# A Mamba and mixture-of-experts layer: input waits, weight split, first tile's banks and head orders changed

**Profile.** How to read it: one execution, slowest core, us unless ns; L and a number is a source line. 1 busy time by engine, 2 the same in 40 slices (tenths; PEclk the granted TensorE clock), 3 DMA queues, 4 the chain that set the end, 5 groups by cost and what they waited for, 6 DMA issues and landing times. The chain is left out here.

```text
span 1586.9 us, 30634 instructions
## 1 busy us (share of the span) xinstructions
PE 1469.3 (93%) x9216; PEld 1212.7 (76%) x9216; DVE 1434.7 (90%) x2884; ACT 1211.2 (76%) x1789; POOL 848.9 (53%) x510
## 2 busy tenths in 40 slices
PE   3265699999999999999999999999999999999998
PEld 1134488978888887978888887878888888889887
DVE  0698999999999999999999999999999999999443
ACT  3655688888888888888888888988888888865332
POOL 1758573846556364665546375665737474661000
PEclk9566899999999999999999999999999999999999
DMA  4232111211112121201212121111302111110000
GB/s 151 72 102 67 55 61 42 85 44 43 45 42 87 41 87 41 73 15 46 80 41 87 41 85 32 53 44 41 93 27 93 61 49 51 48 37 14 1 8 7
DMA packets 50455, 86.91 MB, mean 55 GB/s; under 512 B 4647, under 2 KB 32804, under 8 KB 50340
## 3 DMA queue, kind: packets, MB, share of 16 engines
q1 hardware_dynamic: 49540, 82.52, 16.0%
q10 hardware_dynamic: 800, 3.14, 0.5%
HBM read 80.93 MB, written 4.72 MB: 54 GB/s over the span
## 5 line engine op out<-in xcount | busy, mean ns | idle before, releaser
L608 POOL TENSOR_TENSOR hb<-soft,bbc 128x1024 f32<-128x1024 f32 x256 | 620.2, 2444 | 229.5 <-PE turn L990 196.7
L1043 PEld LDWEIGHTS eo_bank<-w_sb,gated 128*128 128x128 f32 x3840 | 468.3, 192 | 36.4 <-issue 13.1
L1043 PE MATMUL eo_bank<-w_sb,gated 128*128 128x128 f32 x3840 | 488.6, 276 | 3.5 <-DVE o L895 1.6
L819 DVE SCALAR_TENSOR_TENSOR acc<-turn,c_sb,acc 128x256 f32<-128x256 f32 x960 | 405.1, 476 | 6.0 <-PE turn L990 4.5
L663 ACT ACT_TABLE_LOAD x297 | 381.1, 1283 | 5.2
L990 PE MATMUL turn<-ident,hb 128*128 128x128 f32 x2048 | 310.1, 282 | 54.9 <-DVE hb L807 25.5
L990 PEld LDWEIGHTS turn<-ident,hb 128*128 128x128 f32 x2048 | 250.6, 145 | 114.3 <-DVE hb L807 48.1
L748 ACT ACTIVATE s<-h 128x512 f32<-128x512 f32 x384 | 221.8, 597 | 146.6 <-PE h L1029 135.9
L807 DVE TENSOR_TENSOR_SCAN hb<-decay,hb 128x512 f32<-128x512 f32 x256 | 321.1, 1283 | 6.6 <-issue 6.6
L807 DVE TENSOR_TENSOR_SCAN hb<-decay_bank,hb 128x512 f32<-128x512 f32 x256 | 311.4, 1216 | 12.8 <-POOL hb L608 9.5
L883 DVE TENSOR_TENSOR gated<-h,s 128x512 f32<-128x512 f32 x384 | 255.9, 681 | 44.2 <-PE h L1029 34.7
(11 more groups left out here) (87 smaller groups left out, 1411.1 us busy)
## 6 DMA issues: line engine op xcount, KB each, us to landing
bbc<-b_rows SPq DMA_DIRECT2D x128, 512.0 KB, 5.2
x_in<-x_dram SPq DMA_DIRECT2D x16, 256.0 KB, 2.9
x_cur<-x_dram SPq DMA_DIRECT2D x16, 256.0 KB, 3.8
out_dram<-o SPq DMA_DIRECT2D x16, 256.0 KB, 2.4
gated<-w_all_dram ACTq DMA_DIRECT2D x1, 1534.5 KB, 10.4
hb<-w_all_dram ACTq DMA_DIRECT2D x1, 1534.5 KB, 13.8
w_sb<-w_all_dram SPq DMA_DIRECT2D x5, 192.0 KB
b_rows<-cbT SPq DMA_DIRECT2D x16, 32.0 KB, 1.6
```

Source lines behind the costliest of these rows:

```text
L608: pool.tensor_tensor(hb[:, arg % HB_RING, :, :], du[:, h, :].unsqueeze(1).broadcast_to((P, GN, TOK)), bbc[:, r, :].rearrange("p (n t) -> p ...
L819: dve.scalar_tensor_tensor(acc[:, blk, :], turn_bank[pair][:, i * DI:(i + 1) * DI], c_sb[:, blk, n:n + 1], acc[:, blk, :], ALU.mult, ALU.add)\
L1043: mm = pe.matmul(eo_bank[:, blk * P:(blk + 1) * P], gated[:, k % GATED_RING, blk * P:(blk + 1) * P], w3_sb[:, pair, :], start=(n == 0), st ...
```

**Old kernel.**

| what | value |
|---|---|
| median of three runs | 1590.1 us (1587.66 to 1590.45) |
| the profiled execution's own time | 1588.72 us |
| its span in the trace | 1586.9 us |
| TensorE products busy | 1469.3 us (93%) |
| VectorE busy | 1434.7 us (90%) |
| ScalarE busy | 1211.2 us (76%) |
| GpSimd busy | 848.9 us (53%) |

**Task.**

```python
x = x + attn(layernorm(x), ...)   # x: (32, 256, 128) f32
x = x + ffn(layernorm(x), ...)

def attn(x, W_in, W_delta, b_delta, W_B, W_C, A_log, D_param, W_out):   # d_inner 256, 16 states
    u, res = split(x @ W_in)
    u = silu(u)
    delta = softplus(u @ W_delta + b_delta)
    Bm, Cm = u @ W_B, u @ W_C
    A = -exp(A_log)
    # per step t of 256:
    h = exp(d_t[..., None] * A) * h + d_t[..., None] * B_t[:, None, :] * u_t[..., None]
    y_t = einsum('bdn,bn->bd', h, C_t)
    return ((y + u * D_param) * silu(res)) @ W_out

def ffn(x, ...):                  # 8 experts and a shared one, hidden size 341, top 4
    gate = x @ Wg.T + routing_bias
    weights = softmax over the 4 largest, 0 elsewhere
    out = swiglu(x, Ws1, Ws2, Ws3)
    return out + sum_e weights[e] * swiglu(x, W1[e], W2[e], W3[e])
```

**Patch.** Of the ten small inputs w_in and a_log get semaphores of their own and are loaded first; the other eight are awaited only where tile 0's bt, dz and ud steps use them. ScalarE takes the exponential of a_log before it starts the weights' loads. VectorE does both halves of the weight split, right after tile 0's first statistics. The products wi and dz of tile 0 go to the experts' banks h_0, h_1, h_2 and eo. TensorE runs small filler products before tile 0's xT, wi and bt. The head and tail lists of all engines are replaced; the loop lists are the same.

```diff
+FILLERS = {("xT", 0): 16, ("wi", 0): 4, ("bt", 0): 3}
 (SP_HEAD)
-0:load_x.0 0:b_out.0 0:bbc.0.1.2 0:load_cur.0 1:load_x.0 0:bbc.3 2:load_x.0 0:bbc.4.5.6.7 1:b_out.0
+0:load_x.0 0:b_out.0 1:load_x.0 0:load_cur.0 0:bbc.0.1.2 2:load_x.0 0:bbc.3.4.5.6.7 1:b_out.0 1:bbc.0.1.2
...
 (PE_HEAD)
-0:xT.0 0:wi.0.1 0:bt.0 0:dz.0.1 0:turn.0 0:ct.0 0:turn.1.2 0:wi_res.0.1 0:turn.3.4.5.6 1:xT.0 0:turn.7.8 1:wi.0
+0:xT.0 0:wi.0.1 0:bt.0 0:dz.0.1 0:ct.0 0:turn.0.1.2 0:wi_res.0 0:turn.3.4 0:wi_res.1 0:turn.5.6.7 1:xT.0
...
 (DVE_HEAD)
-0:ln.0 1:ln.0 0:scan0.0 0:scan1.0 2:ln.0 0:scan0.1 0:scan1.1 0:c.0 0:scan0.2 0:scan1.2 0:sum.2 0:scan0.3 0:sum.3
+0:ln.0 0:scan0.0 0:scan1.0 0:scan0.1 1:ln.0 0:c.0 0:scan1.1 0:scan0.2 0:sum.2 2:ln.0 0:scan0.3 0:scan1.2 0:sum.3
...
 (POOL_HEAD)
-0:rstd.0 1:rstd.0 0:delta.0 0:du.0 0:dbu.0.1.2.3.4.5.6.7.8.9.10.11.12.13.14.15 2:rstd.0 1:delta.0 1:du.0
+0:rstd.0 0:delta.0 0:du.0 0:dbu.0.1.2.3.4.5 1:rstd.0 0:dbu.6.7.8.9.10.11.12.13.14.15 2:rstd.0 1:delta.0 1:du.0
...
+        FIRST_BANK = {("wi", 0): h_bank[0], ("wi", 1): h_bank[1], ("dz", 0): h_bank[2], ("dz", 1): eo_bank,
+                      ("zb", 0): h_bank[2], ("zb", 1): eo_bank}
+
+        def bank_of(turn, step, arg):
+            return FIRST_BANK.get((step, arg), side) if first(turn) else side
...
-        SMALL = 10
+        SMALL = 8
...
+                sp_eng.dma_start(w_in_sb[:, :], w_in).then_inc(w_in_in, 16)
+                sp_eng.dma_start(a_sb[:, :, :], a_log.rearrange("(k p) n -> p k n", p=P)).then_inc(a_in, 16)
...
 (ScalarE)
-                    if first(turn) and (step, arg) in (("wi", 1), ("soft", 0)):
-                        cut_hi(step == "soft")
...
             act.preload_act_table_set(EXP_TABLE)
+            act.wait_ge(a_in, 16)
+            act.activation(a_sb[:, :, :], a_sb[:, :, :], ACT.Exp).then_inc(a_exped, 1)
             act.wait_ge(blank, 2)
             for dst, src, landed in ((stage_in, w1_all, w1_in), (stage2_in, w2_all, w2_in)):
                 act.dma_start(dst, src.rearrange("p (g c) -> p g c", g=GROUPS)).then_inc(landed, 16)
-            act.wait_ge(small_in, 16 * SMALL)
-            act.activation(a_sb[:, :, :], a_sb[:, :, :], ACT.Exp).then_inc(a_exped, 1)
...
 (VectorE)
-            def cut_lo(second):
-                dve.wait_ge(w_hi, 2 if second else 1)
-                hi, lo = (w2h, w2l) if second else (w1h, w1l)
-                dve.tensor_tensor(lo[:, :], stage2 if second else stage, hi[:, :].bitcast(F32), ALU.subtract).then_inc(w_lo, 1)
+            def split(whole, landed, hi, lo, nth):
+                dve.wait_ge(landed, 16)
+                dve.tensor_copy(hi[:, :], whole).then_inc(w_hi, 1)
+                dve.wait_ge(w_hi, nth)
+                dve.tensor_tensor(lo[:, :], whole, hi[:, :].bitcast(F32), ALU.subtract).then_inc(w_lo, 1)
...
                     if first(turn) and step == "ln":
                         dve.wait_ge(a_exped, 1)
                         dve.tensor_scalar(a_sb[:, :, :], a_sb[:, :, :], -1.0, None, ALU.mult).then_inc(a_ready, 1)
-                    if first(turn) and step == "c":
-                        cut_lo(False)
-                        cut_lo(True)
+                        split(stage, w1_in, w1h, w1l, 1)
+                        split(stage2, w2_in, w2h, w2l, 2)
...
 (TensorE)
+            def stay_busy(times):
+                for _ in range(times):
+                    pe.matmul(turn_bank[0][:, 0:P], ident[:, :], ident[:, :], start=True, stop=True)
...
+                    own_bank = first(turn) and (step, arg) in FIRST_BANK
+                    if first(turn):
+                        stay_busy(FILLERS.get((step, arg), 0))
...
                         pe.wait_ge(wi_ready, count(turn, NH, NH))
-                        side_free(last)
+                        if first(turn):
+                            pe.wait_ge(small_in, 16 * SMALL)
+                        if not own_bank:
+                            side_free(last)
...
             pe.wait_ge(consts, CONSTS)
-            pe.wait_ge(small_in, 16 * SMALL)
```

More of the change, by code:

```diff
@@ L109 @@
+3:wo.0 2:h2.6 2:w3.4 4:turn.4.5 2:h1.7 2:w3.5 2:h2.7 2:h1.8 2:w3.6 2:h2.8 2:w3.7 2:h2.9
 """
@@ L157 @@
+15:w3.11 15:h1.13.14 15:w3.12.13.14 15:h2.14 15:w3.15 15:h1.15.16 15:h2.15.16 15:w3.16 15:h1.17.18 15:w3.17.18
+15:h2.17 15:w3.19 15:h2.18.19 15:w3.20 15:h1.19.20 15:w3.21.22.23 15:h1.21 15:h2.20.21 15:w3.24.25 15:h1.22
+15:w3.26.27 15:h2.22 15:h1.23 15:w3.28.29.30.31 15:h2.23 15:w3.32.33.34.35
 """
 ACT_HEAD = """
-0:xn.0 0:xT.0 0:wi.0.1 0:bt.0 0:zb.0.1 0:soft.0 1:xn.0 0:decay1.0.1 0:ud.0 0:decay0.0 0:decay1.2.3.4
-0:decay0.1.2 0:first.0.1 0:ud.1 0:decay0.3 0:wi_res.0 0:decay0.4 0:decay1.5.6 0:decay0.5 0:decay1.7.8.9
@@ L181 @@
-2:silu.14.15 5:wi.0 3:x1n.0 2:silu.16.17 4:decay0.10 4:decay1.12.13
+0:xn.0 0:xT.0 0:wi.0.1 0:ud.0 0:bt.0 0:zb.0.1 0:soft.0 0:decay0.0 0:decay1.0 0:decay0.1
+0:decay1.1.2.3.4.5 0:ud.1 0:first.0 0:decay0.2 0:decay1.6 0:first.1 0:decay0.3 0:decay1.7 1:xn.0 0:decay0.4 0:wi_res.0
+0:decay1.8 0:decay0.5.6 0:wi_res.1 0:decay1.9 1:xT.0 0:decay0.7.8 0:decay1.10 0:decay0.9.10 0:decay1.11.12
+0:decay0.11 1:wi.0.1 0:decay1.13.14 1:bt.0 0:decay0.12.13.14 0:decay1.15 0:decay0.15 1:zb.0.1 1:soft.0
+1:decay1.0.1 1:decay0.0.1.2 2:xn.0 1:decay1.2 1:decay0.3.4 1:decay1.3.4.5.6 1:first.0 1:decay1.7.8 1:decay0.5
@@ new lines @@
+1:first.1 1:decay0.6 1:ud.0.1 1:decay1.9.10.11 1:decay0.7 1:wi_res.0.1 1:decay1.12.13 2:xT.0 1:decay1.14
+1:decay0.8.9.10 2:wi.0.1 1:decay0.11 1:decay1.15 1:decay0.12 2:bt.0 1:decay0.13.14 0:x1n.0 1:decay0.15 2:zb.0
+3:xn.0 2:zb.1 2:soft.0 0:x1T.0 0:xh.0 2:decay1.0 0:silu.0.1 2:decay0.0 2:decay1.1.2 2:decay0.1 0:silu.2.3
+2:decay1.3 2:decay0.2 0:silu.4 2:first.0.1 0:silu.5.6 2:decay0.3 0:gate_exp.0 2:decay1.4.5.6 2:decay0.4
+0:silu.7.8 2:decay0.5 2:ud.0 2:decay1.7.8.9 2:decay0.6 0:silu.9.10.11 2:wi_res.0.1 0:silu.12.13 2:decay0.7
@@ new lines @@
+3:xT.0 2:decay1.10.11 2:decay0.8 2:decay1.12 2:ud.1 2:decay1.13 2:decay0.9 0:silu.14.15.16 4:xn.0 0:silu.17
+3:wi.0 2:decay0.10 1:x1n.0 2:decay0.11 3:wi.1 0:silu.18 2:decay0.12 3:bt.0 0:silu.19.20 2:decay0.13.14
+2:decay1.14.15 2:decay0.15 3:zb.0 0:silu.21.22 3:zb.1 3:soft.0 1:x1T.0 1:xh.0 0:silu.23 0:weigh.0 1:silu.0.1
+3:decay0.0 3:decay1.0.1 3:decay0.1 1:silu.2 0:weigh.1 1:silu.3.4 3:decay0.2 3:decay1.2 3:first.0.1 3:decay1.3
+3:decay0.3 3:decay1.4 1:silu.5.6 3:decay1.5 3:decay0.4 3:decay1.6.7.8 1:gate_exp.0 3:decay0.5 1:silu.7.8
@@ new lines @@
+3:decay0.6 3:decay1.9.10 1:silu.9 3:wi_res.0 1:silu.10.11 3:wi_res.1 3:decay0.7 4:xT.0 3:ud.0 3:decay1.11
+1:silu.12.13 3:decay0.8 3:decay1.12.13 3:ud.1 3:decay0.9.10 1:silu.14.15.16 4:wi.0.1 1:silu.17.18 3:decay0.11
+3:decay1.14.15 4:bt.0 3:decay0.12.13 1:silu.19.20 3:decay0.14 2:x1n.0 3:decay0.15 4:zb.0 1:silu.21.22 4:zb.1
+4:soft.0 1:silu.23 2:x1T.0 2:xh.0 5:xn.0 1:weigh.0 2:silu.0.1 4:decay1.0 4:decay0.0 4:decay1.1.2 4:decay0.1
+2:silu.2.3 1:weigh.1 2:silu.4 4:decay0.2 4:decay1.3 4:first.0.1 4:decay0.3 2:silu.5.6 4:decay0.4 4:decay1.4.5
@@ L182 @@
+4:decay0.5 2:gate_exp.0 4:decay1.6 2:silu.7.8 4:decay1.7 4:decay0.6 4:decay1.8.9 4:wi_res.0 2:silu.9 4:wi_res.1
+2:silu.10 4:ud.0 2:silu.11 4:decay0.7 4:ud.1 2:silu.12.13 5:xT.0 4:decay1.10 4:decay0.8 4:decay1.11 4:decay0.9
+2:silu.14.15 3:x1n.0 5:wi.0 2:silu.16.17 4:decay0.10 4:decay1.12.13
 """
@@ new lines @@
+14:decay1.0.1.2 14:decay0.1 12:silu.1.2.3.4 11:weigh.1 14:decay0.2 14:decay1.3 14:first.0.1 14:decay0.3
+12:silu.5.6 12:gate_exp.0 14:decay0.4 15:xn.0 14:decay1.4.5 14:decay0.5 14:decay1.6.7.8 12:silu.7.8 14:wi_res.0
+14:decay0.6 12:silu.9.10 14:wi_res.1 12:silu.11 14:decay0.7 14:ud.0 15:xT.0 12:silu.12.13 14:decay0.8
+14:decay1.9.10 14:decay0.9 12:silu.14.15 13:x1n.0 14:ud.1 12:silu.16 15:wi.0 14:decay0.10 14:decay1.11.12.13
+14:decay0.11 12:silu.17 15:wi.1 12:silu.18 14:decay0.12 15:bt.0 12:silu.19.20 14:decay0.13.14 14:decay1.14.15
@@ new lines @@
+14:decay0.15 15:zb.0 12:silu.21.22 15:zb.1 15:soft.0 12:silu.23 13:x1T.0 13:xh.0 12:weigh.0 13:silu.0.1
+15:decay0.0 15:decay1.0.1.2.3 15:decay0.1 13:silu.2.3.4 15:decay0.2 15:first.0 12:weigh.1 15:first.1 15:decay0.3
+13:silu.5.6 15:decay1.4.5 15:decay0.4 13:gate_exp.0 15:decay1.6.7.8 15:decay0.5 15:decay1.9.10 13:silu.7.8
+15:decay0.6 15:wi_res.0 13:silu.9.10.11 15:decay0.7 13:silu.12.13 15:decay0.8 15:decay1.11.12 15:decay0.9
+13:silu.14.15 15:ud.0 15:decay0.10 14:x1n.0 13:silu.16.17 15:wi_res.1 15:decay1.13 15:decay0.11 15:decay1.14.15
@@ L207 @@
+13:silu.18.19.20.21 15:decay0.12 14:x1T.0 15:decay0.13 13:silu.22.23 15:decay0.14 14:xh.0 13:weigh.0
+15:decay0.15 14:silu.0 13:weigh.1 14:silu.1.2.3 15:ud.1 14:silu.4.5.6.7.8 14:gate_exp.0
+14:silu.9.10.11.12.13.14.15.16.17.18 15:x1n.0 14:silu.19.20.21.22 15:x1T.0 15:xh.0 14:silu.23 15:silu.0.1
 14:weigh.0 15:silu.2.3.4 14:weigh.1 15:silu.5.6.7 15:gate_exp.0
@@ L236 @@
-2:gated.3 4:c.0 4:scan0.2 2:gated.4 2:gate.0 4:scan0.3 4:sum.2.3 2:gated.5 2:ev.0 2:gated.6 4:scan0.4 3:x1.0
-4:scan1.2.3 2:ginv.0 4:scan0.5 2:gated.7 4:sum.4 2:ev.1 6:ln.0 2:gated.8 4:scan0.6 4:sum.5.6 2:gated.9
```

(109 more changed lines are left out.)

211 lines of the change are left out of this document (60 added, 151 removed).

**Outcome.** Run time went down by 0.88%.

The change took the kernel from a median of 1588.9 us to 1574.3 us (four runs each; 1572.6 to 1577.1 after). The ratio is 0.9912, with a 95% interval from 0.9890 to 0.9934: 14.6 us faster, where 21 us were forecast.

What follows compares the result with a forecast made beforehand. The prediction took TensorE to pace the kernel from about 200 us, with a serial chain and then VectorE limiting before. Terms of 9, 4 and 8 us sum to 21 us, nearly all reaching the end: 1569 us, range 1562 to 1578.

Steps and rivals of the forecast that it cites:

- the steps up to the first scan: Input wait and bank terms, ahead of the first scan at 51.92 us: the first scan starts 13 us earlier.
- No idle time: From about 200 us on, TensorE has no idle time at the full clock, so what the prologue loses is never made up.
- Input waits: First term, tile 0's prologue: products needing the remaining inputs wait until about 17.3 us, in place of 26.6 us; 9 us gained.
- Banks and fillers: Second term, 26.6 to 38.15 us: three products back to back, and GpSimd's rstd no longer ahead of delta; together 4 us.
- The split: Third term: VectorE's two subtractions, 59.27 to 67.12 us, move into idle time ahead of the scans; 8 us gained.
- The new head and tail lists: The reordered head and tail around the unchanged loop may give or take 2 or 3 us.
- The way to a slower kernel: Fillers and late weights push splits past the first scan, new orders stall around tiles 0 to 2: 1594 us; slower 0.03.

**Why the prediction was right, and its steps not.**

The forecast was 1569 us with a range of 1562 to 1578; 1574.3 us were measured. The direction and the place were right: the time is gained ahead of the loop, in tile 0. That the time fell inside the range is in part luck: the steps up to the first scan gained 6.5 us more than was said, and the new order of steps lost far more than was said. In what follows xn is the normalized input, bt and dz are the small products that come after tile 0's two silus, rstd is a step of the layer norm's statistics on GpSimd, and a tile's y is the step in which VectorE has summed all its states.

**The main cause of the gain: the chain to the first scan.** The time is paced by a full TensorE from about 200 us on (from 200 to 240 us it is busy for 39.52 of 40 us before and for 40.00 after), so a lead at tile 1 mostly stays: it was 14.8 us there and 14.6 us at the end. "No idle time", as the prediction had it, is a little too strong: between 210 and 1450 us of the kernel before TensorE waited 10.2 us for VectorE's gated products. The chain starts with the wait for all ten small inputs. With those waits split up alone, in the kernel before, the first scan came at 41.24 instead of 51.92 us and the median fell by 9.5 us: that is the main cause, about two thirds of the gain. With the whole change the first scan came at 32.41 us.

**Input waits, forecast as 9 us: sized too small.** The prediction took the landing of the last inputs from the trace of before, 17.3 us, and let bt start there. It started at 14.63 us, 12.0 us earlier than before. The change also starts the experts' weights behind a_log's exponential, at 4.58 and not 1.71 us. The last small input is bias. Its issue on SyncE (start us, length us) and its line in the list of DMA issues (what is loaded, queue, count, KB, us from issue to landing), with one of the earlier loads, before:

```profile
10.57 1.20 SPq L501 DMA_DIRECT2D bias_sb<-bias_dram  x1
...
w_cb_sb<-w_b_dram SPq DMA_DIRECT2D x1, 16.0 KB, 11.7
...
bias_sb<-bias_dram SPq DMA_DIRECT2D x1, 4.0 KB, 6.6
```

After:

```profile
5.75 0.43 SPq L507 DMA_DIRECT2D bias_sb<-bias_dram  x1
...
w_cb_sb<-w_b_dram SPq DMA_DIRECT2D x1, 16.0 KB, 2.3
...
bias_sb<-bias_dram SPq DMA_DIRECT2D x1, 4.0 KB, 8.8
```

Before, the small loads shared the DMA engines with 3 MB of weights (busy share 0.98 from 5 to 10 us), and SyncE took up to 2.94 us to issue one of them. After, the first of them were ahead of the weights and landed in 2 to 3 us. The last two, the gate's weights and bias, were not, and bias took 2.2 us longer from issue to landing than before. It landed 2.6 us earlier all the same, at about 14.6 us and not 17.2, because SyncE came to it at 5.75 us and not at 10.57. The weights themselves landed hardly later for their later start: 12.3 and 17.0 us where it was 12.1 and 16.2. VectorE waited 7.33 us for the first of them, and that wait cost nothing, as the split still ended 9.85 us ahead of the first scan.

**Banks and fillers, forecast as 4 us with GpSimd's order: sized too small.** The prediction priced the three products, bt and two dz, back to back at the old speeds, 9 us, beside 6 us if all ran as fast as the last. With the fillers all of them did, and from bt's start to the last dz product's end it took 5.5 us instead of 11.5. Without the fillers bt took 3.62 us instead of 1.88 and the first scan came 2.1 us later; with wi and dz put back into the one shared bank it came 2.6 us later. So the first scan moved by 19.5 us, where 13 us were forecast.

**The split, forecast as 8 us: right in the first tile, uncertain at the end.** It now ends at 22.56 us in time in which VectorE has nothing to do. Moved alone in the kernel before, it brought tile 0's y forward by 7.2 us, but the median by 3.5 us only, with an interval of 1.4 to 5.4. By the prediction's own logic the change could then have given 19.5 + 7.9 = 27 us; the kernel without the stall of the next step reached 23.1.

**The new head and tail lists, forecast as plus or minus 2 or 3 us: this step failed.** The tail shows no effect: from the last y to the end both kernels took 122.9 us. The head does. Between the first scan and tile 0's y the kernel after takes 89.9 us, though 7.9 us of subtraction are gone from a stretch that took 84.6 us before. The new head puts tile 1's rstd on GpSimd behind six products, while VectorE's list wants tile 2's statistics after only a few scans; x_in is one buffer, so its next load waits for tile 1's xn. VectorE stood 8.77 us, and GpSimd 6.49 us for B rows that SyncE could issue only behind that load. With tile 1's ln, rstd and xn taken ahead of the scans and all else as in the kernel after, both waits were gone, tile 0's y came at 113.65 instead of 122.27 us, and the kernel took 1567.4 us (ratio 0.9848 against 0.9912). With the whole code change and the old lists it took 1571.3 us. The stall's 8.8 us are the larger part of what tile 0 lost; longer scans (3.3 us for the same 36) and one tile's statistics more (1.2 us) are the rest. The prediction gave the new head a flat allowance and did not follow the lists, which the diff prints, for the one buffer that the orders of four engines depend on. The way to a slower kernel that it named came true in one half: new orders did stall in-order engines around tiles 0 to 2, at about a third of the price needed to undo the gain. The other half, fillers and late weights that push the split past the first scan, did not.

**The parts.** Waits alone gained 9.5 us and the split alone 3.5 us. Leaving out fillers or banks lost some 3.5 us each. That makes 20 us; the whole code with the old lists gained 19.2 us, and with the new lists 14.6 us. The agreement proves little: each of the four has an interval some 2 to 4 us wide, and the last two were taken with the new lists.

**What to carry to other kernels.**

When a change brings new instruction orders with it, follow each single-buffered tile (here x_in) through the new lists of all engines that must touch it, since an early consumer on one engine and a late producer on another make a wait that no duration of an instruction shows. A lead is best read at the point where the pacing engine becomes full: here the start of tile 1's y gave the gain in the median to within 2 us for six of the seven changed kernels; with the split moved alone it was 7.3 us there and 3.5 us in the median. Start large loads behind the small ones that head the chain, if the large ones have slack; their users here ended 9.85 us ahead of what needed them. No kernel had this reordering alone, so what it is worth by itself is not shown.

**What the runs showed of the hardware that was not expected.**

- Two VectorE operations on the same 3072 columns have different prices: the copy took 1.76 us, the subtraction 3.36 us, and the forecast had taken 3 us or more for each. The Trainium skill, in "VectorE: DVE Perf Modes", section "Mode 2×_2P — use both read ports for one tensor", says that a copy with one input can read its tensor through both ports while an operation on two tensors can't; the trace agrees, with a ratio of 1.9.
- VectorE operations with two inputs in SBUF and GpSimd's products hold each other up, and either can be the one that pays. The first subtraction took 4.59 us in the kernel before, where GpSimd's product ran for its first 1.37 us, and 3.36 us in the kernel after, where GpSimd was idle. Scans whose decay lies in SBUF took up to 3.4 us beside GpSimd's products and 1.2 us alone; but the one at 57.30 us of the kernel before took 1.20 us beside a product, and that product took 3.35 us in place of 2.34. Scans with the decay in a PSUM bank took 1.2 us in either case. The Trainium skill, in "SBUF — State Buffer", section "Who interferes with whom", says that an instruction of VectorE with two SBUF inputs contends with GpSimd's reads, and that one with at most one SBUF input, outside the two-port modes, does not; the trace agrees.
- TensorE's rate in the prologue can't be read from the granted clock of the windows: it is 1.00 from 10 to 20 us with and without the fillers, while the four bt products took 1.88 and 3.62 us. The view counts as full what lies ahead of the trace's first record of the clock. That record, of the full level (2.4 GHz), begins at 34.9 us in the kernel before, 6.0 us in the kernel after and 18.8 us without the fillers, and the products become fast there: the first dz at 31.00 us of the kernel before took 3.75 us and the second at 36.20 took 1.95. The ratio of 1.9 is close to that of the two levels, 2.4 and 1.2 GHz.
- The loop has a spread of its own. From tile 4's first y to tile 15's first, with the same loop lists, the profiled executions took 990.0 us before, 990.2 us after, 994.1 us with the split alone, 988.3 us with the waits alone and 993.1 us without the own banks. TensorE's longest wait from 210 to 1450 us, that of its h products for VectorE's gated, moves with it (total us, times, longest us; before, the split alone, the waits alone):

```profile
PE h L1027 <- DVE gated L883: 10.2, 16, 1.1
...
PE h L1020 <- DVE gated L877: 12.5, 25, 1.8
...
PE h L1036 <- DVE gated L886: 8.3, 17, 1.0
```

  Without the own banks it is 15.2 us. With the split alone the trace has one more thing: after such a wait of 1.6 us at 578 us the clock was granted at half for 3.4 us from 580.8 us on, and the kernel before has no such stretch between 182 and 1584 us. The longer waits, 2.3 us, and this stretch, an estimated 1.7 us (half of 3.4), together make up the 4 us that the split alone lost of its 7. Why these waits differ was not found. Ten executions with the split alone against fourteen of the kernel before leave 1.4 to 5.4 us for its gain, so that the loss isn't one execution's alone; in the kernel without own banks the profiled execution was the slowest of four (1582.0 us, median 1579.9), and its lead fell from 10.9 us at tile 1's y to 6.8 us at the last.
